# A table of letters in place of a spreading rule for the order of work in an attention kernel

**Trace summary.** One profiled execution on the slowest core, in us unless ns is written; L12 is line 12 of the kernel. 1 busy time (PEld: TensorE's weight loads), 2 busy tenths in 40 slices (PEclk: granted clock), 3 DMA queues, 4 the chain that ended last, 5 costly groups with the idle time before them and its releaser, 6 DMA issues. The chain is left out here.

```text
span 2009.9 us, 54738 instructions
## 1 busy us (share of the span) xinstructions
PE 1818.6 (90%) x22604; PEld 1274.7 (63%) x22604; DVE 1383.7 (69%) x2674; ACT 1525.7 (76%) x3199; POOL 1343.4 (67%) x798
## 2 busy tenths in 40 slices
PE   3788988998999999999999999999999997899997
PEld 2455655565656565656565656565656564798986
DVE  5886868685858585858585858585858582655563
ACT  2487787889797978797879797879797986346463
POOL 2475866777787877787778787778777887223232
PEclk8899999999999999999999999999999998899998
DMA  3002010010000000000000000000000021513110
GB/s 118 9 4 58 27 43 2 18 49 18 28 18 28 18 29 17 28 18 28 18 28 18 28 18 28 18 28 17 28 17 28 18 70 46 223 64 126 64 33 22
DMA packets 45623, 75.09 MB, mean 37 GB/s; under 512 B 5568, under 2 KB 32448, under 8 KB 44224
## 3 DMA queue, kind: packets, MB, share of 16 engines
q1 hardware_dynamic: 45376, 71.59, 11.2%
HBM read 33.82 MB, written 20.97 MB: 27 GB/s over the span
## 5 line engine op out<-in xcount | busy, mean ns | idle before, releaser
L490 POOL TENSOR_TENSOR p_lo<-p_full,p_hi 128x1024 f16<-128x1024 f32 (+1 forms) x640 | 1164.7, 1841 | 413.2 <-ACT p_full L553 412.8
L552 ACT ACTIVATE p_hi<-psum 128x512 f16<-128x512 f32 (+3 forms) x1280 | 723.2, 565 | 224.7 <-PE psum L853 126.6
L603 DVE TENSOR_REDUCE row_max<-psum 128x1 f32<-128x512 f32 (+3 forms) x1280 | 722.8, 603 | 99.4 <-PE psum L815 69.2
L553 ACT ACTIVATE p_full<-psum 128x512 f32<-128x512 f32 (+3 forms) x1280 | 730.4, 573 | 0.0
L873 PE MATMUL psum<-v,p_hi 128*128 128x65 f16 x4352 | 499.4, 193 | 34.5 <-DVE z_pair L649 30.3
L875 PE MATMUL psum<-v,p_hi 128*128 128x64 f16 x4352 | 501.7, 196 | 0.0
L877 PE MATMUL psum<-v,p_lo 128*128 128x65 f16 x4352 | 497.5, 192 | 0.0
L847 PE MATMUL psum<-qa,ka 128*128 128x512 f16 (+3 forms) x1280 | 445.7, 349 | 34.4 <-ACT p_full L553 23.8
L873 PEld LDWEIGHTS psum<-v,p_hi 128*128 128x128 f16 x4352 | 410.8, 97 | 99.6 <-issue 51.9
L851 PE MATMUL psum<-qb,kb 128*128 128x512 f16 (+3 forms) x1280 | 446.4, 349 | 0.0
L875 PEld LDWEIGHTS psum<-v,p_hi 128*128 128x128 f16 x4352 | 407.8, 97 | 55.6 <-issue 1.2
(11 more groups left out here) (128 smaller groups left out, 2785.3 us busy)
## 6 DMA issues: line engine op xcount, KB each, us to landing
zT_dram<-z_T SPq DMA_DIRECT2D x16, 1024.0 KB, 4.4
z_rest<-zT_dram SPq DMA_DIRECT2D x5, 2048.0 KB, 9.3
qb<-qa SPq DMA_DIRECT2D x128, 64.0 KB, 1.9
ka<-ka SPq DMA_DIRECT2D x128, 64.0 KB, 1.9
shared_z<-zT_dram SPq DMA_DIRECT2D x3, 2048.0 KB, 10.4
shared_z<-xT_dram SPq DMA_DIRECT2D x8, 512.0 KB, 7.1
xs<-x_dram SPq DMA_DIRECT2D x8, 512.0 KB, 9.5
out_dram<-res SPq DMA_DIRECT2D x8, 512.0 KB, 3.4
```

Source lines behind the costliest of these rows:

```text
L490: nc.gpsimd.tensor_tensor(p_lo[:, at % NP, cols], p_full[:, at % NP, cols], p_hi[:, at % NP, cols], ALU.subtract).then_inc(probs_split, 1)
L552: nc.scalar.activation(p_hi[:, at % NP, to], lane_bank(a)[:, P * f:QB], ACT.Exp, scale=1.0 / SCORE)
L553: nc.scalar.activation(p_full[:, at % NP, to], lane_bank(a)[:, P * f:QB], ACT.Exp, scale=1.0 / SCORE).then_inc(lane_read, 1)
L603: nc.vector.reduce_max(row_max[:, n % MAXES, t, c:c + 1], bank_of(r)[:, 0:chunk_width(n, t, c)], AX.X).then_inc(ring_read, 1)
```

**Old kernel.**

| what | value |
|---|---|
| time, median of 3 | 2007.89 us (2007.85 to 2008.1) |
| the profiled execution's own time | 2011.7 us |
| its span | 2009.9 us |
| TensorE busy | 1818.6 us (90%) |
| ScalarE busy | 1525.7 us (76%) |
| VectorE busy | 1383.7 us (69%) |
| GpSimd busy | 1343.4 us (67%) |
| mean granted TensorE clock | 0.975 |
| attention ends, feed-forward begins | about 1700 us |

**Computes.**

```python
q = einsum('bsd,dhk->bshk', x, W_Q); k = ...W_K; v = ...W_V
scores = einsum('bqhc,bshc->bhqs', q, k) / sqrt(64)
scores = where(causal_mask, -1e6, scores)
z = einsum('bhqs,bshc->bqhc', softmax(scores), v)
x = layernorm(x + einsum('bqhc,chd->bqd', z, W_out) + b_out)
h = layernorm(x) * gamma + beta            # feed-forward
z = silu(h @ dequant(fc1) + fc1_bias) @ dequant(fc2) + fc2_bias
out = layernorm(x + (x + 0.5 * z))
```

**Modification.** The tables of steps, the cost estimates and the spreading rule are taken out. The order inside a unit is read from PATTERN, one letter an item: s scores, p products, c chunk, t turn, g group, v values, o outputs, z out. Every letter takes the next item of its own queue. The numbers of items, the items done for the next unit (2 slots, 6 groups, 12 chunks, 2 turns) and the buffers are as before. In the first unit's preparation the place of a turn among the chunks is set by a condition in place of the former helper.

```diff
-EARLY, LATE = {27: 0, 29: 1, 31: 2, 34: 3, 36: 4, 38: 5}, {0: 6, 1: 7}
-V_STEPS = [7, 11, 16, 19]
-FIRST_MAXIMA, TAIL_MAXIMA = {37: 3, 38: 3, 39: 3}, [2, 2, 1]
-AHEAD_SLOTS, TAIL_SCORES = 2, [0, 1, 3]
-DVE_SHARE = 0.80
-AHEAD_BLOCKS = 2
+AHEAD_SLOTS, AHEAD_GROUPS, AHEAD_CHUNKS, AHEAD_TURNS = 2, 6, 12, 2
+PATTERN = """
+cccccsppsstcppos
+ccscsscps
+ccppscpccvtsscos
+ggcpppzcspsccspcps
+ppccocsvsppsts
+cccsscpsccs
+ppcccpspcscccspocs
+sccczpppstscpcs
+sppssps
+cpcccspcppscscpoccs
+gsptpsppspps
+csspccspccs
+scpspcvss
+cppocsgzcpcppsppccss
+pccscppsstps
+pssgpsppps
+ppogsvsppsps
+cpccsccscscpccs
+cptpstpcssgps
+gsppppppposscs
+z
+""".split()
...
 def pair_order(m):
...
+    slots = [(m, i) for i in range(AHEAD_SLOTS, NSLOT)] + [(m + 1, i) for i in range(AHEAD_SLOTS)]
+    queue = {
+        "s": [("scores", n, i, u) for n, i in slots for u in range(2)],
+        "p": [("products", m, i, u) for i in range(NSLOT) for u in range(2)],
+        "c": [("chunk", m, *x[1:]) for x in ALL_CHUNKS[AHEAD_CHUNKS:]] + [("chunk", m + 1, *x[1:]) for x in ALL_CHUNKS[:AHEAD_CHUNKS]],
+        "t": [("turn", m, n) for n in range(AHEAD_TURNS, NBLK)] + [("turn", m + 1, n) for n in range(AHEAD_TURNS)],
+        "g": [("group", m, g) for g in range(AHEAD_GROUPS, GROUPS)] + [("group", m + 1, g) for g in range(AHEAD_GROUPS)],
+        "v": [("values", m + 1, u) for u in range(NQ)],
+        "o": [("outputs", m, n) for n in range(NBLK)],
+        "z": [("out", m, q) for q in range(NQ)],
+    }
     side = background(m)
...
+    order = [x for i in range(AHEAD_SLOTS) for x in side[i]]
+    for letter in "".join(PATTERN):
+        x = queue[letter].pop(0)
+        if x[1] < UNITS:
+            order.append(x)
+        if x[0] == "scores" and x[1] == m and x[3] == 1:
+            order += side[x[2]]
+    assert not any(queue.values())
+    return order if m < UNITS - 1 else order + [("store", m)]
```

More of the change, by code:

```diff
@@ L119 @@
 STORE_STEP = 6
[L122 to L179, removed]
+ALL_CHUNKS = [x for n in range(NBLK) for x in chunks_of(n)]
 def background(m):
@@ L214, in pair_order @@
 def pair_order(m):
[L216 to L225, removed]
-    side = background(m)
[L227 to L255, removed]
@@ L256, in pair_order @@
-    return order if more else order + [("store", m)]
+    slots = [(m, i) for i in range(AHEAD_SLOTS, NSLOT)] + [(m + 1, i) for i in range(AHEAD_SLOTS)]
[9 more added lines that the diff above has]
+    }
@@ L263, in first_order @@
     order += [("peaks", 0, 0, 1 + 3 * FIRST_W), ("scales", 0, 0, 1 + 3 * FIRST_W), ("w", 0, 0)]
-    groups = list(EARLY.values())
+    groups = list(range(AHEAD_GROUPS))
     for u in range(NQ):
@@ L269, in first_order @@
     order.append(("w", 0, 1))
-    order += [(x[0], 0, *x[1:]) for x in first_maxima()]
+    for x in ALL_CHUNKS[:AHEAD_CHUNKS]:
+        order.append(("chunk", 0, *x[1:]))
+        order += [("turn", 0, n) for n in range(AHEAD_TURNS) if x == chunks_of(n + 1)[1]]
     return order + [("scores", 0, i, u) for i in range(AHEAD_SLOTS) for u in range(2)]
```

**Estimate beforehand.** Attention was taken as bound by TensorE; 45 to 55 us of maxima and output waits plus about 12 of lane and ring waits, less 10 to 15 given back, made about 50 us less: 1958 us, range 1925 to 1998 us.

**Outcome.** Faster: a run takes 6.4% less time than it did.

The kernel takes 1880.38 us (median of 4 runs, 1879.8 to 1881.22) against 2007.99 us: a ratio of 0.9363, 95% interval 0.9352 to 0.9374. The forecast was 1958 us with a range of 1925 to 1998 us; the gain, 128 us, is about 2.5 times the one forecast.

What follows compares the result with a forecast made beforehand.

Steps and rivals of the forecast that it cites:

- The direction and what can be won: In attention, the change could win only TensorE's waits; faster by over 0.2% had a chance of 0.82.
- The size of the waits: TensorE's waits: about 99 us in the listed rows, about 115 us once corrected, 125 us over all of attention.
- The addition: TensorE's listed waits were understated: one noted as 1.94 us lost about 2.1; 100 such waits made the total about 115 us.
- The share that goes: In attention, most waits for maxima and outputs go (45 to 55 us), and a third of lane and ring waits (about 12).
- The 10 to 15 us that the last seven products were to give back: At a unit's end, products two items behind the last score may wait 1 us a unit for ScalarE and GpSimd.
- The way to the other side: In attention, score-lane waits grow from 1.5 to 9 us a unit, giving back 120 us: about 2065 us; slower: 0.12.

**Why the prediction was wrong.**

The direction and what can be won were right: TensorE bounds attention, no work is added or removed, and the gain is waiting of TensorE. Counted from the starts of its matmuls, TensorE waited 200 us in attention before and 70 us after; attention ends 131 us earlier, and the kernel went from 2007.99 to 1880.38 us. That is the main cause, and it is shown: the table brings each item to TensorE when what it needs is done. In the steady units (a unit is one of the 16 parts of attention, one head pair of one sequence) the waiting goes from 9.3 to 0.2 us of a period of about 100 us, and one such unit shows TensorE busy for 91.1 of 91.1 us.

Point by point:

- **The size of the waits was the first step that failed.** The forecast took 99 us from the rows of TensorE's waits between 100 and 1600 us, added 0.17 us to each of about 100 listed waits, and came to 115 us (125 over all of attention). Counted from starts there were 162 us in that stretch and 200 in all of attention. The addition was of the right size (19 us on 117 waits that show as idle time). What it missed were 146 further waits over 0.1 us, too short to show behind matmul records whose ends lie past the true cost (starts 0.22 us apart, records of 0.38), which with still shorter ones held 35 us, and 9 us in rows that it had not listed. The row of weight loads had hints of them: 96 waits for a score lane (one of the three PSUM banks for scores) where the matmul row had 36, 60 for maxima where it had 20.
- **The share that goes was the second.** The forecast let the waits for maxima and outputs go nearly whole, and that was so: they fell from 59.5 to 0.9 us in the listed rows. But it let only a third of the waits for score lanes and for ring banks (the four PSUM banks that the other items share) go. In the listed rows the lane waits fell from 20.9 to 2.2 us, and in the count from starts the waiting before scores fell from 51 to 13 us (after the first 100 us), before turns (the transposes of a block's maxima) from 42 to 0.6, before products from 43 to 7.
- **The granted clock stood in the sum at nothing.** From 100 us to the end of attention TensorE ran at a granted clock of 0.50 (1.2 GHz) for 36 us before and for 14 us after the change, worth about 10 of the 130 us. The five falls after 400 us in the old order each came within 1.2 us after a wait of about 2 us, and the new order, which has no such waits in its steady units, has none; that those waits caused them was not tested.
- **The 10 to 15 us that the last seven products were to give back did not come.** From 100 us to the end of attention, products waited 4.0 us in all for GpSimd's subtraction, 3.4 of it in the last unit, which has no next unit's work between. Elsewhere, between the last score and these products stand a projection of six 512-column matmuls (1.3 us) and a score of the next unit, and the first of the products belongs to an earlier slot.
- **The way to the other side, ScalarE overrun by neighbouring scores, did not happen.** ScalarE is 93% busy in a steady unit (85.1 of 91.1 us, 84.6 of 99.7 before), and the mean time from the end of a score's matmul to the end of its exponentials fell from 1.60 to 1.33 us (mean of units 7 to 14).

Why the old order waited has two parts, and the runs bear on both. The first is shown: an item close behind a projection pays. From the end of a projection's matmuls to the end of VectorE's half of it 2.1 us pass at best, and 2.9 us in the old order at the place where TensorE lost most, because ScalarE's half comes first, behind the exponentials in ScalarE's queue; VectorE takes its items in order, so outputs and turns behind a projection are late. Exchanging two neighbouring items in the new table, so that a projection stood ahead of one block's outputs, cost 11 to 12 us, 0.95 us a unit at exactly the product that needs them. The Trainium skill, Perfetto Trace Analysis, section "Tensor Engine Instruction (MATMUL, LD_WEIGHTS)", calls the execution queues of ScalarE, VectorE and GpSimd strictly first in, first out; the traces agree: VectorE stood idle ahead of a projection's half up to 1091.14 us, though the products of the outputs behind it had ended about 1090.5, and began the outputs only at 1092.56.

The second is that these waits are not a sum of separate places. Moving just one projection a unit behind the outputs in the old order took its wait away and gained 10 us instead of 34 (2.1 us in 16 units), since more than half came back at turns and lanes. Mending a dozen places at once took 5.8 us a unit away, brought 3 back, and gained 29 us; mending the next ones lost 16 us again. The new sequence of scores and products with everything else at the old places was 62 us slower than before (2070.69 us), the reverse 98 us slower (2106.44 us); in the latter the merge of the two orders laid three transposes a unit directly behind the division that they need, and transposes waited 5.0 us a unit (80 us in 16 units). So neither half brings the gain, while how much worse it is by itself stays open. Cutting ScalarE's work by a fifth in the old order gained only 33 us, cutting VectorE's by a third 47 us. So neither one engine's load nor the mended places explain the 128 us; the runs point to the fit of the two sequences. What the fit consists of can be read, not proved, from one stretch of one unit (7 of its 40 slots, from the first score of slot 30 to that of slot 37), before and then after. A chunk is a piece of the scores computed only for the row maximum, a values item a projection to v. (Columns: stretch, length, busy us of TensorE matmul, weight load, VectorE, ScalarE, GpSimd, then clock, DMA share, GB/s.)

```profile
1079.30:1097.00 17.70, 14.83 (x204) 9.31 (x202) 5.95 (x10) 17.30 (x36) 13.41 (x8) 1.00 0.10 23
```

```profile
998.90:1014.50 15.60, 15.60 (x236) 11.10 (x235) 8.99 (x17) 15.23 (x33) 12.92 (x8) 1.00 0.08 19
```

Before, it held no chunk and no values: ScalarE was busy for 17.3 of 17.7 us, VectorE for 6.0, and TensorE starved. After, seven chunks and one values item stand in it, VectorE works 9.0 us, and TensorE has more to do (236 matmuls instead of 204) in less time. No run moved these chunks alone into the stretch, so how much of the gain is this stays open.

**What to carry to other kernels.**

Size a reordering from the starts of the bounding engine's instructions against the shortest distance that the same pair has. The weight-load row has hints of the short waits too, but its waits summed to 215 us from 100 to 1600 us where the count from starts gave 162. Idle rows that rest on modelled ends hide the short waits and shorten the long ones, here by 54 of 162 us together. Look also at the granted clock of each stretch, since a stretch at half clock looks like waiting in such a count. An engine's in-order queue makes a two-engine item, such as a projection split between ScalarE and VectorE, a block for all that stands behind it; put what TensorE soon needs ahead of it. In this kernel, where three engines are busy over 75% of the bounding one's time, a repair of one place, and of a dozen, gave a third of its worth, and half of the good order gave nothing: expect to search for an order as a whole.

**What the runs showed that was not expected.**

The steady schedule repeats to within hundredths of a microsecond: with the new table most units after the fifth last 91.1 us each, and a wait at a given item has the same length in unit after unit, so a cost of 0.95 us at one item can be read off directly. Latencies need not be short to be free: after the change the outputs of block 1 are ready 4.96 us after their last product (1.4 us before) and nothing waits for them, because the next product stands far enough behind.
